# New order of the calls on GpSimd, ScalarE and VectorE in an eight-core kernel of four pre-norm layers

### What does this kernel compute?

```python
x = L0_attn_x                                     # (16, 256, 256), float32
x = x + L0_attn(_layernorm(x))                    # gated linear recurrence
x = x + L0_ffn(_layernorm(x))                     # SwiGLU, weights looked up
x = x + L1_attn(_layernorm(x))                    # attention over channels
x = x + L1_ffn(_layernorm(x))                     # SwiGLU, ternary weights

# L0_attn: block-diagonal gates (16 blocks of 16), then a scan over time
gate_x, gate_a = sigmoid(x @ ig_w + ig_b), sigmoid(x @ ag_w + ag_b)
log_a = -8.0 * gate_a * softplus(a_param); a = exp(log_a)
nx = x * gate_x * where(t == 0, 1.0, sqrt(1.0 - exp(2.0 * log_a)))
h[t] = a[t] * h[t-1] + nx[t]
# L0_ffn: every weight is lut[idx], a table of 16 values, 256 -> 688 -> 256
down(silu(gate(x)) * up(x))
# L1_attn: softmax(q^T k / sqrt(8)) over the 256 channels, times v^T, then Wo
# L1_ffn: 256 -> 1024 -> 256, weights in bf16, ternary with a scale per group of 64
q = clip(round(w_g / mean(abs(w_g))), -1, 1) * mean(abs(w_g))
rms_norm(silu(gate(x)) * up(x)) @ q_proj
```

### Which lines change?

The calls of three engines are put in another order: those of GpSimd (constants, gate blocks, the ternary loads, the powers of the layer norms, the sums), of ScalarE and of VectorE. No call is added or left out, and each keeps its operation, operands, waits and buffers. The order on TensorE and of SyncE's loads is the same. The diff, cut to its core (left out are the middle of the VectorE list, the middle of ScalarE's and some neighbouring lines of the same kind):

```diff
--- before.py
+++ after.py
@@ -380,40 +380,40 @@
                 g.tensor_tensor(t_ri[:, tiles(b)], t_ms[:, tiles(b)], minus_half[:], ALU.pow)._wait_ge(t_var, b + 1).then_inc(t_rin, 1)
 
             spread_rows()
+            first_step()
             identity()
-            first_step()
             head_mask()
-            gate_blocks()
             ln_pow(1, 0)
             ln_shift(1, 0)
+            gate_blocks()
             load_ternary(0)
             ln_pow(1, 1)
-            load_ternary(1)
             ln_shift(1, 1)
             ln_pow(2, 0)
             ln_shift(2, 0)
+            load_ternary(1)
             ln_pow(2, 1)
             ln_shift(2, 1)
             load_ternary(2)
...
@@ -534,13 +534,13 @@
             lookup_high(0)
             ln_copy(1, 0)
             gate_tanh(1, 0, 0)
+            decay_square(0, 0)
             gate_tanh(0, 0, 0)
-            decay_square(0, 0)
             gate_tanh(1, 1, 0)
             lookup_high(1)
             decay_square(1, 0)
+            gate_tanh(0, 1, 0)
             ln_norm_odd(1, 1)
-            gate_tanh(0, 1, 0)
             decay(0, 0)
             multiplier(0)
             lookup_high(2)
...
@@ -550,57 +550,57 @@
             ln_copy(1, 1)
             ternary_mean(0, 0)
             gate_tanh(0, 0, 1)
+            lookup_high(4)
             gate_tanh(0, 1, 1)
-            lookup_high(4)
             gate_tanh(1, 0, 1)
-            gate_tanh(1, 1, 1)
-            decay(0, 1)
-            ternary_abs(1)
             decay_square(0, 1)
             ln_norm_odd(2, 0)
             lookup_high(5)
-            decay(1, 1)
+            decay(0, 1)
+            gate_tanh(1, 1, 1)
+            ln_copy(2, 0)
             decay_square(1, 1)
-            ln_copy(2, 0)
             ternary_mean(0, 1)
             lookup_high(6)
             multiplier(1)
+            decay(1, 1)
             f_silu(0, 0)
             f_silu(1, 0)
             lookup_high(7)
+            ternary_abs(1)
             lookup_high(8)
+            f_silu(2, 0)
             ternary_mean(1, 0)
             f_high(0, 0)
             f_high(1, 0)
-            f_silu(2, 0)
+            f_silu(3, 0)
...
@@ -621,63 +621,63 @@
             ternary_out(3)
             ln_copy(4, 0)
             s_exp(1, 0)
+            ternary_mean(4, 1)
             s_exp(1, 1)
-            ternary_mean(4, 1)
             t_silu(0, 0)
             t_silu(1, 0)
             ternary_abs(5)
+            t_square(0, 0)
+            t_high(0, 0)
             pb_copy(1)
-            t_high(0, 0)
+            t_square(1, 0)
             t_high(1, 0)
+            ternary_mean(5, 0)
             t_silu(2, 0)
-            t_square(0, 0)
-            t_square(1, 0)
-            ternary_mean(5, 0)
             ternary_out(4)
             ternary_mean(5, 1)
-            t_square(2, 0)
             t_high(2, 0)
             t_silu(3, 0)
             t_silu(4, 0)
+            t_square(2, 0)
+            t_high(3, 0)
+            t_silu(5, 0)
+            t_high(4, 0)
             t_square(3, 0)
-            t_high(3, 0)
-            t_high(4, 0)
+            ln_norm_odd(4, 1)
+            t_silu(6, 0)
             t_square(4, 0)
-            ln_norm_odd(4, 1)
-            t_silu(5, 0)
-            t_silu(6, 0)
             ln_copy(4, 1)
+            t_high(5, 0)
             t_square(5, 0)
-            t_high(5, 0)
-            t_high(6, 0)
+            t_silu(7, 0)
             t_square(6, 0)
-            t_silu(7, 0)
             t_silu(0, 1)
             t_square(7, 0)
+            t_silu(1, 1)
+            t_high(6, 0)
+            t_square(0, 1)
+            t_high(0, 1)
+            ternary_out(5)
+            t_silu(2, 1)
+            t_high(1, 1)
+            t_silu(3, 1)
+            t_square(1, 1)
+            t_high(2, 1)
+            t_high(3, 1)
+            t_square(2, 1)
+            t_silu(4, 1)
+            t_square(3, 1)
+            t_silu(5, 1)
+            t_square(4, 1)
             t_high(7, 0)
-            ternary_out(5)
-            t_silu(1, 1)
-            t_high(0, 1)
-            t_square(0, 1)
-            t_square(1, 1)
-            t_high(1, 1)
-            t_silu(2, 1)
-            t_silu(3, 1)
-            t_high(2, 1)
...
@@ -896,62 +896,62 @@
                 v.scalar_tensor_tensor(xr[:, t, :], halves(bank[DOWN_BANK[b]])[:, t % ST, :], t_ri[:, t:t + 1],
                                        xr[:, t, :], ALU.mult, ALU.add)._wait_ge(t_y[b], 1).then_inc(y_ok[b], 1)
 
-            clear_blank()
             entries()
             groups()
+            clear_blank()
+            table_parts()
             gate_bias()
-            table_parts()
             table_spread(0)
             table_spread(1)
+            softplus(0)
             table_spread(2)
+            softplus(1)
             masks(0, 0)
+            softplus(2)
             masks(0, 1)
+            softplus(3)
             ln_stats(1, 0)
+            softplus(4)
             ln_stats(1, 1)
-            softplus(0)
+            softplus(5)
             ln_mean(1, 0)
             ln_mean(1, 1)
-            softplus(1)
             masks(0, 2)
+            softplus(6)
+            masks(0, 3)
+            softplus(7)
             ln_var(1, 0)
-            softplus(2)
-            masks(0, 3)
-            softplus(3)
             masks(1, 0)
-            ln_norm_even(1, 0)
             masks(1, 1)
             masks(1, 2)
+            softplus(8)
+            ln_norm_even(1, 0)
+            masks(1, 3)
             ln_stats(1, 2)
+            masks(2, 0)
+            masks(2, 1)
             ln_stats(1, 3)
             ln_mean(1, 2)
-            softplus(4)
+            masks(2, 2)
             ln_mean(1, 3)
-            masks(1, 3)
+            masks(2, 3)
             ln_var(1, 1)
-            softplus(5)
...
@@ -1064,36 +1064,36 @@
             ternary_clamp(3)
             ternary_cut(3)
             add_to_x(3, 0)
-            ternary_sign(3)
             ln_stats(4, 0)
             ln_stats(4, 1)
+            ternary_sign(3)
             ln_mean(4, 0)
+            ln_mean(4, 1)
             ternary_signed(3)
-            ln_mean(4, 1)
             ternary_hat(3)
             ln_var(4, 0)
             ternary_sub(3)
             qk_odd(1)
+            ln_norm_even(4, 0)
             ternary_add(3)
-            ln_norm_even(4, 0)
             s_max(1)
             s_bias(1)
             ln_low(4, 0)
+            ternary_clamp(4)
             s_recip(1)
             p_norm(1, 0)
-            ternary_clamp(4)
             p_norm(1, 1)
             ternary_cut(4)
             ternary_sign(4)
+            t_mult(0, 0)
             ternary_signed(4)
-            t_mult(0, 0)
+            t_mult(1, 0)
             ternary_hat(4)
-            t_mult(1, 0)
+            t_low(0, 0)
             ternary_sub(4)
-            t_low(0, 0)
+            t_low(1, 0)
             ternary_add(4)
             t_mult(2, 0)
-            t_low(1, 0)
             add_to_x(3, 1)
             ln_stats(4, 2)
             ln_stats(4, 3)
@@ -1104,42 +1104,42 @@
             ln_var(4, 1)
             ternary_cut(5)
             t_mult(4, 0)
+            t_low(2, 0)
             ternary_sign(5)
             ln_norm_even(4, 1)
...
-            ln_low(4, 1)
+            t_mult(7, 0)
+            ternary_sub(5)
             t_low(5, 0)
-            ternary_sub(5)
-            t_mult(7, 0)
+            t_mult(0, 1)
             ternary_add(5)
-            t_low(6, 0)
-            t_mult(0, 1)
-            t_low(7, 0)
             t_variance(0)
             t_mult(1, 1)
             t_low(0, 1)
             t_low(1, 1)
             t_mult(2, 1)
+            t_low(2, 1)
             t_mult(3, 1)
-            t_low(2, 1)
+            t_low(6, 0)
+            t_mult(4, 1)
             t_low(3, 1)
-            t_mult(4, 1)
             t_mult(5, 1)
             t_low(4, 1)
-            t_low(5, 1)
+            t_low(7, 0)
             t_mult(6, 1)
             result(0)
+            t_low(5, 1)
             t_mult(7, 1)
             t_low(6, 1)
             result(1)
+            t_variance(1)
             t_low(7, 1)
-            t_variance(1)
             result(2)
             result(3)
 
```

More of the change, by code:

```diff
@@ L400, in _ @@
             load_ternary(3)
-            load_ternary(4)
             ln_pow(3, 1)
             ln_shift(3, 1)
+            load_ternary(4)
             ln_pow(4, 0)
@@ L407, in _ @@
             t_sum_up(1, 0)
+            ln_pow(4, 1)
+            ln_shift(4, 1)
             t_sum_up(2, 0)
-            ln_pow(4, 1)
             t_sum_up(3, 0)
-            ln_shift(4, 1)
             t_sum_up(4, 0)
@@ L414, in _ @@
             t_sum_up(6, 0)
+            t_sum_up(1, 1)
             t_pow(0)
-            t_sum_up(1, 1)
             t_sum_up(2, 1)
@@ L574, in _ @@
             f_high(1, 0)
-            f_silu(2, 0)
+            f_silu(3, 0)
             f_high(2, 0)
-            f_silu(3, 0)
-            f_high(3, 0)
             f_silu(4, 0)
```

(142 more changed lines are left out.)

### What did one profiled run look like?

The page is one execution under the profiler, slowest core; times in us unless marked ns, Lnnn a source line. Parts: engine busy times, 40 slices in busy tenths (PEclk is TensorE's granted clock), DMA queues, the critical chain, the costliest instruction groups (busy, mean ns, idle before and its releaser), DMA issues.

```text
span 126.8 us, 2767 instructions; the slowest of 8 cores (125.7 to 126.8 us)
## 1 busy us (share of the span) xinstructions
PE 117.0 (92%) x1014; PEld 85.8 (68%) x1014; DVE 106.3 (84%) x267; ACT 79.9 (63%) x164; POOL 31.1 (25%) x59
## 2 busy tenths in 40 slices
PE   4999999689899999999999998999699998999990
PEld 1333544145358469998994886747498887899990
DVE  3679999999999999996994997198499999975832
ACT  4100959995979544726588449824898858686720
POOL 6705350000400002201401005006101394244620
PEclk9999999999999999999999999999999999999999
DMA  2898899935000000004102206100600000000022
GB/s 29 177 311 280 278 260 171 275 147 165 5 3 0 5 0 0 0 5 61 25 0 41 47 0 68 15 0 0 84 2 0 5 0 0 0 3 5 0 83 83
DMA packets 5293, 8.34 MB, mean 66 GB/s; under 512 B 544, under 2 KB 3616, under 8 KB 5280
## 3 DMA queue, kind: packets, MB, share of 16 engines
q1 hardware_dynamic: 3648, 6.59, 17.4%
q0 software_dynamic: 1632, 1.57, 9.4%
HBM read 9.21 MB, written 0.52 MB: 77 GB/s over the span
## 4 chain that ended last, share of the span: by engine, by line
PE 73%; DVE 15%; ACT 5%; issue 3%; POOL 2%; DVEq 0%; POOLq 0%; ACTq 0%
PE bank L1156 45%; PE bank L1193 16%; PE bank L1182 6%; PE bank L1173 3%; DVE th_lo L887 2%; DVE f_sh L884 2%; PE bank L1315 1%; DVE mask L792 1%; DVE q_a L860 1%; PE bank L1246 1%; DVE q_a L852 1%; POOL ln_rs L368 1%; DVE q_a L856 1%; ACT p_e L506 1%; DVE p_n L880 1%
## 5 line engine op out<-in xcount | busy, mean ns | idle before, releaser
L1193 PE MATMUL bank<-mask,table 128*32 128x512 bf16 (+1 forms) x432 | 25.1, 369 | 1.5 <-DVE fw_lo L799 1.0
L792 DVE TENSOR_SCALAR mask<-idx,entry 128x2048 bf16<-128x2048 int16 (+1 forms) x36 | 24.4, 713 | 0.8 <-DMA idx<-gu_idx 0.8
L368 POOL TENSOR_TENSOR ln_rs<-ln_ve,minus_half 128x2 f32<-128x2 f32 x8 | 8.8, 1103 | 47.3 <-DVE ln_ve L772 47.3
L1193 PEld LDWEIGHTS bank<-mask,table 128*32 128x32 bf16 x432 | 9.9, 96 | 14.4 <-DVE mask L792 4.7
L1156 PE MATMUL bank<-n_hi,tw 128*128 128x256 f32 x64 | 16.6, 296 | 1.9 <-DVE n_lo L782 1.5
L1156 PE MATMUL bank<-n_lo,tw 128*128 128x256 f32 x64 | 15.7, 283 | 0.0
L1156 PEld LDWEIGHTS bank<-n_hi,tw 128*128 128x128 f32 x64 | 12.2, 191 | 2.9 <-DVE n_lo L782 2.1
L1156 PE MATMUL bank<-n_hi,fw_hi 128*128 128x256 f32 x44 | 13.3, 303 | 0.0
L377 POOL TENSOR_TENSOR t_acc<-t_acc,t_sq 128x256 f32<-128x256 f32 x12 | 9.2, 764 | 15.9 <-ACT t_sq L528 15.4
L1156 PE MATMUL bank<-n_lo,fw_hi 128*128 128x256 f32 x44 | 12.5, 283 | 0.0
L1156 PE MATMUL bank<-n_hi,fw_lo 128*128 128x256 f32 x44 | 12.4, 283 | 0.0
(11 more groups left out here) (134 smaller groups left out, 290.4 us busy)
## 6 DMA issues: line engine op xcount, KB each, us to landing
idx<-gu_idx SPq DMA_DIRECT2D x4, 512.0 KB, 8.7
idx<-dn_idx SPq DMA_DIRECT2D x3, 512.0 KB, 4.2
q_b<-w_gu POOLq DMA_DIRECT2D x4, 256.0 KB, 6.1
idx<-gr_idx SPq DMA_DIRECT2D x2, 384.0 KB, 6.7
xr<-L_attn_x SPq DMA_DIRECT2D x2, 256.0 KB, 8.1
q_b<-w_pr POOLq DMA_DIRECT2D x2, 256.0 KB, 4.1
out<-xr SPq DMA_DIRECT2D x4, 128.0 KB, 1.7
qkw<-L_attn_Wq SPq DMA_DIRECT2D x1, 256.0 KB, 4.7
```

Source lines behind the costliest of these rows:

```text
L368: g.tensor_tensor(rs[k][:, tiles(b)], ve[k][:, tiles(b)], minus_half[:], ALU.pow)._wait_ge(ln_ve[k], b + 1).then_inc(ln_rs[k], 1)
L792: ins = v.tensor_scalar(mask[n % MR][:, :, 0:w], idx[l % IR][:, 0:4 * w].rearrange("p (j w) -> p j w", w=w), entry[:, e:e + 1], None, ALU. ...
L1193: last = mm(lookup_bank(l)[j * QUAD:(j + 1) * QUAD, :], table[:, e, k, :], mask[n % MR][:, j, 0:w], start=(e, k) == (0, 0), stop=(e, k) == ...
```

### How fast was the old version?

| | before |
| --- | --- |
| time, median of 3 runs | 129.1 us (128.87 to 129.17) |
| profiled execution, span of the slowest core (core 4) | 126.8 us |
| spans of the eight cores | 125.7 to 126.8 us |
| TensorE matmul busy | 117.0 us (92%) |
| TensorE weight load busy | 85.8 us (68%) |
| VectorE busy | 106.3 us (84%) |
| ScalarE busy | 79.9 us (63%) |
| GpSimd busy | 31.1 us (25%) |
| chain that ended last | TensorE 73%, VectorE 15%, ScalarE 5%, issue 3%, GpSimd 2% |

### What happened to the run time?

About level: a run takes 0.45% more time than it did.

The kernel after takes 129.5 us (median of 20 runs, 129.13 to 130.0) against 129.0 us for the kernel before in the same rounds: a ratio of 1.0045, 95% interval 1.0032 to 1.0057. It is slower by 0.45%, which is 0.58 us of 129.0.

A forecast was written before the change was run, and what follows sets the result against it. TensorE was taken to bound most of the span, reordered engines mattering only where it waits. Start +0.3 us, table load 0, 90 to 105 us -0.6 us, last 5 us nothing: sum -0.3 us, 128.8 us, range 127.4 to 130.2 us.

The forecast's parts named there:

- Nothing was counted for the last 5 us: End of the kernel: the new order changes nothing in the last 5 us, where TensorE is the bound; counted 0.
- nothing was said to need the late high parts soon: Late order, in the 90 to 105 us term: t_high(5..7,0) can stand behind the squares, as nothing needs them soon.
- The squares were said to move ahead: Late order: the squares go ahead of t_high(5..7,0), counted with t_mult and t_low ahead of ternary steps as -0.6 us.
- The late warm-up is swallowed: Start: blank matmuls and lookups about 1.0 us later, mostly swallowed by TensorE's 1.5 us of waits from 16 to 30 us.
- The start as a whole costs 0.3 us: First 30 us: late warm-up mostly swallowed, softplus gain, first lookup_low calls behind more masks; net +0.3 us at 30 us.
- What the softplus steps give back: Start: softplus steps move into VectorE's idle time ahead of the first mask, which gives back some 0.3 us.
- The further table load costs nothing: ScalarE, beside the end of the lookups: one more exponential table load of 1.28 us falls in idle time; counted 0.
- The new order from 90 to 105 us gives 0.6 us: 90 to 105 us: TensorE lacked 1.76 us; t_mult and t_low ahead of ternary steps, squares earlier; -0.6 us.
- The way to the slower side: Whole late start kept through the ring of masks, late gain small: 129.9 us; slower by over 0.2% had chance 0.31.

### Why was the prediction wrong?

The forecast was 128.8 us, faster by 0.3 us; the kernel became 0.58 us slower (129.5 us for 129.0, ratio 1.0045). The range of 127.4 to 130.2 us held it, the direction did not.

The main cause is the order of calls at the end of the last layer. With four of them moved forward again in the new order (`t_high(7,0)`, `t_silu(7,1)` on ScalarE, `t_low(7,0)`, `t_mult(7,1)` on VectorE) the ratio fell from 1.0045 to 0.9988, by 0.74 us, and the slow-down was gone; with the new last part alone in the kernel before, that kernel became 0.71 us slower (1.0055). A second loss, nearly as large, is 0.62 us in the first 28 us (with the old start alone the ratio was 0.9997), and a gain of 0.75 us in the middle makes up for one of the two: 0.62 - 0.75 + 0.71 = 0.58 us. These three are the steps from the kernel after over two kernels between to the kernel before, so their sum must come out; it is no proof that the parts add. They don't in every order: with the old last part behind the new start and middle the ratio was 1.0145, in part because TensorE's granted clock fell on some cores.

- **Nothing was counted for the last 5 us, since TensorE bounds them, and nothing was said to need the late high parts soon.** This is the step that failed. The sum had a gain up to 105 us and no term at all from there to the last 5 us, and both late waits fall into that stretch (119.1 and 122.0 us of a span of 127.6). TensorE is busy there without a gap only as long as the calls of the two sequences come in its own order. It does `t_down(7,0)` ahead of all but one of the `t_down` calls of the second sequence, so `t_high(7,0)`, put behind `t_square(4,1)`, and `t_low(7,0)`, put behind `t_low(4,1)`, were needed at once; and the sums of squares of the second sequence need the square that comes last, behind a silu and a product that the new order has later. The squares were said to move ahead of `t_high(5,0)` to `t_high(7,0)`; in the diff `t_high(5,0)` moves ahead of its square. From the first sequence's sums to `t_down(7,0)` TensorE took 9.2 us for 8.6, from there to the second's 2.9 for 2.4. The first two of the four calls moved alone gave 0.15%, inside the noise; all four together gave 0.57%.
- **The late warm-up is swallowed.** Right, and the start was off by 1.23 us where 1.0 was forecast. With the blank tile first again the kernel took as long as after (ratio 1.0042 for 1.0045). It was swallowed sooner than forecast: at the first transposes of the layer norm, 6 us behind the first mask, 0.04 us of the earlier start was left. VectorE had almost no idle time for 23 us behind its first mask (at most 0.7 us on any core), and each core's span was the start of that mask plus 119.4 to 120.0 us before.
- **The start as a whole costs 0.3 us.** Mis-sized: it costs 0.62 us. What the softplus steps give back (0.3 us in the sum) no run shows by itself. The term that was not in the sum is `gate_blocks`. On GpSimd it moved behind the first power of the layer norm, from a time when VectorE waited for its indices to one when VectorE set the pace. With it alone moved back the ratio fell from 1.0045 to 1.0013, 0.41 us, with intervals that just touch; TensorE's last matmul came 0.50 us earlier. Beside it a VectorE normalisation took 0.64 us for 0.40 and a mask 0.94 for 0.74, while the statistics of the layer norm between them took 0.42 us for 0.41. The Trainium skill's page "SBUF — State Buffer", section "Who interferes with whom", says that VectorE's `tensor_scalar` can enter a mode that shares a port pair with GpSimd, and that one then blocks the other for a whole instruction; the trace agrees in kind, as the normalisation and the masks are tensor_scalar operations; in which mode they ran no run here shows. The rest of the start's cost, some 0.2 us, wasn't taken alone. In the trace the recurrences, now behind two more masks, end 20.4 us behind the first mask for 19.5, and `gated_x(1)` then waits 0.34 us for its tanh.
- **The further table load costs nothing.** It is there (1.28 us, three loads where there were two), and the time shows no price that could be told: the kernel with the old start and this load inside is as fast as before. TensorE loses 0.13 us between 38 and 39 us behind the first mask, which may be this load or `ternary_abs(1)` behind it; that wasn't tried.
- **The new order from 90 to 105 us gives 0.6 us.** Right in kind: TensorE's busy time there rose by 0.4 us, its waits of 0.39 us for a product and 0.17 us for a low part are gone, and the whole middle part is worth 0.75 us, as two kernels show that differ only in it: with the start old and all else new the ratio was 0.9997, with the last part alone new 1.0055. Of the 1.76 us that TensorE lacked there, 1.20 us was one wait for the low part of the layer norm, and this wait is as long in the kernel after.
- **The way to the slower side was the whole start kept, 129.9 us.** The sign was right, the reason only in part: the start was indeed carried to the end, but the warm-up wasn't what made it, and alone it would have been outweighed by the middle. What was missing was the loss at the end.

### What carries over to other kernels?

When the order of calls on helper engines changes and TensorE's doesn't, go down TensorE's list and ask of each wait where its producer now stands, also near the end, where TensorE looks like the only bound: a call behind one that waits for something later is as late as that one. Watch calls of GpSimd that move from a time when VectorE is idle to one when VectorE sets the pace. To compare two traces whose cores start at different times, line them up at the first operation that waits for a load, and match TensorE's matmuls one by one; when a part is put back, look for a new wait at the seam before its time is read as the part's price.

### What did the runs show of the hardware?

- The indices landed at different times on the cores: VectorE's first mask began at 6.0 to 7.3 us in one execution of the kernel before and at 6.4 to 8.3 us in one of after, and the span followed it nearly one for one. Of the 1.5 us between the two profiled spans (126.8 and 128.3 us) 1.0 us is this (first masks at 7.24 and 8.25 us), not the change.
- The 22 blank matmuls took from 6.3 to 7.8 us on the cores of one execution of the kernel before, started at the same time. They began 0.43 us apart at first and 0.22 us apart later, and the change came at 4.7 us on core 1, the fastest, and at 7.8 us on core 0, the slowest: the two levels of TensorE's clock.
- TensorE's granted clock fell to its lower level (1.2 of 2.4 GHz) on four of eight cores of the kernel with the old last part behind the new middle, after two stretches of 3 us in which it was busy for 2.4 and 2.0 to 2.3 us, and those cores ended 1.2 to 1.8 us later against the first mask than the median of the rest (121.4 to 121.9 us for 120.15). The four cores that kept the clock had been busy for as little there (2.41 and 2.09 us on core 0, 2.42 and 1.98 us on core 3). The Trainium skill's page "TensorE: Matmul & The Clock Gate", section "HAM oscillation — how this bites in real kernels", tells of a matmul loop whose waits for DMAs throw TensorE back to the lower clock in the middle of the kernel. The windows of this kernel agree in that the clock fell behind waits, with a mean granted clock of 0.59 and 0.84 in the two stretches that follow on core 4; but the waits here were for other engines, and none of them was longer than 0.75 us.
